# An attention layer with routed experts: results scattered back by token, expert tiles spaced wider, a denser mix, reciprocals in pieces

### What is the reference?

```
xn = layernorm(x)                         # x: 4 x 2048 x 256, float32
q, k, v = split(xn @ W_qkv.T + b_qkv)     # 16 heads of 16
probs = softmax(q @ k.T / 4 - slope[h] * |pos_q - pos_k|)
s = (probs @ v) @ W_out.T + b_out
scores = sigmoid(xn @ router.T)           # 8 experts; the better half of them by group, then the best 2
y[t] = sum over its 2 experts e of share[t, e] * (silu(xn @ w_gate[e]) * (xn @ w_up[e])) @ w_down[e]
g = silu(y + shared expert's output)
out = x + s * g
```

### What does the change do?

1. The expert tiles begin 12,600 columns apart and not 11,600. The tanh of a tile comes four chunks behind its gate matmuls (before: three), the gate product five (before: four), and the down matmuls lie at least 5,000 columns behind the gate's (before: 3,000).
2. The mix is placed from 358% and not from 336%; it still ends at 395%.
3. The result of a tile is stored by two indirect DMAs, each row at its token's own place (choice 0 and choice 1 apart; rows that belong to no token go behind them). The mix then reads four groups of 128 tokens at once with two plain DMAs of 512 KB, into two buffers (before: indirect DMAs of 128 KB for each group and choice, eight groups ahead).
4. The loads of a tile's weights and tokens and its stores wait for given chunks.
5. In the deliver stage the reciprocals of the last sums are computed in four pieces after blocks 4, 5, 6 and 7, and the check of them after block 7.

```diff
-FF_SIDES = (("turn", 0, 3), ("gate", 1, 1), ("down", 0, 3))
-FF_EACH = 11600
-FF_PARTS = {"turn": ("turn", 0), "take": ("turn", 1), "gate": ("gate", 0), "up": ("gate", 0), "tanh": ("gate", 3), "hid": ("gate", 4),
+FF_SIDES = (("turn", 0, 3), ("gate", 1, 1), ("down", 0, 5))
+FF_EACH = 12600
+FF_PARTS = {"turn": ("turn", 0), "take": ("turn", 1), "gate": ("gate", 0), "up": ("gate", 0), "tanh": ("gate", 4), "hid": ("gate", 5),
-MIX_FROM, MIX_TO = 336, 395
-PAIRS_AHEAD = 8
+MIX_FROM, MIX_TO = 358, 395
+PAIRS_AHEAD = 2
+PADDING = P
+PACE_W, PACE_XS, PACE_YS = 1500, (3300, 5100), (1500, 3300)

 ...
-        "tile_of": np.tile(np.arange(NBLK * TT, dtype=np.float32)[None], (P, 1)),
+        "tile_of": np.tile(PADDING / P + np.arange(2 * NBLK * TT, dtype=np.float32)[None], (P, 1)),

 ...
-    assert 100 * ENDS[FF_AT[-1]["down"] + 1] < (MIX_FROM - PAIRS_AHEAD) * BATCH
+    assert 100 * ENDS[FF_AT[-1]["down"] + 1] < (MIX_FROM - 4) * BATCH
-    fetch_at = lambda t, n: chunk_at(MIX_FIRST + (t - PAIRS_AHEAD) * MIX_GAP + n * MIX_GAP // 2)
+    after = lambda part, i, columns: min(NC, chunk_at(min(ENDS[FF_AT[i][part]] + columns, ENDS[-1])))
+    fetch_at = lambda j, n: chunk_at(MIX_FIRST + (TT * (j - PAIRS_AHEAD) + TT // 2 * n) * MIX_GAP)

 ...
+        back_of = r.sb("back_of", [P, 2, TILES_IN], I32)
-        fetched = early[:, 0:2 * PAIRS_AHEAD * D].rearrange("p (n k d) -> p n k d", k=2, d=D)
+        pairs = early[:, 0:2 * PAIRS_AHEAD * TT * D].rearrange("p (n k t d) -> p n k t d", k=2, t=TT, d=D)
-        tile_of = r.sb("tile_of", [P, NT])
-        high_int = r.sb("high_int", [P, 2, NT], I32)
+        tile_of = r.sb("tile_of", [P, 2 * NT])
+        high_int = low[:].bitcast(I32)

 ...
-        pairs = fetched
+        returned = keep["ys"][PADDING:PADDING + 2 * NBLK * TB, :].rearrange("(n j t p) d -> n j p t d", n=2, t=TT, p=P)

 ...
+                    if i > 1:
+                        pool.wait_ge(expd, after("turn", i - 2, PACE_W))
+                        if i > 1:
+                            pool.wait_ge(expd, after("turn", i - 2, PACE_XS[t]))
-                    dst = keep["ys"][i * TILE_IN:(i + 1) * TILE_IN, :].rearrange("(t p) d -> p t d", p=P)
-                    pool.dma_start(dst, ys[:, i % 2]).then_inc(ys_out[i % 2], 16)
-
-                def fetch(t):
-
-                    if t >= PAIRS_AHEAD:
-                        pool.wait_ge(mixed, t - PAIRS_AHEAD + 1)
+                    for t in range(2):
+                        pool.wait_ge(expd, after("down", i, PACE_YS[t]))
+                        nc.gpsimd.indirect_dma_start(keep["ys"], index(back_of[:, t, i:i + 1]), ys[:, i % 2, t, :], None).then_inc(ys_out[i % 2], 16)
+
+                def fetch(j):
+
+                    if j >= PAIRS_AHEAD:
+                        pool.wait_ge(mixed, TT * (j - PAIRS_AHEAD + 1))
-                        pool.wait_ge(expd, fetch_at(t, n))
-                        nc.gpsimd.indirect_dma_start(pairs[:, t % PAIRS_AHEAD, n, :], None, keep["ys"],
-                                                     index(keep["place"][:, n, t:t + 1])).then_inc(mix_in[t % PAIRS_AHEAD], 16)
+                        pool.wait_ge(expd, fetch_at(j, n))
+                        pool.dma_start(pairs[:, j % PAIRS_AHEAD, n], returned[n, j]).then_inc(mix_in[j % PAIRS_AHEAD], 16)

 ...
-                    pool.wait_ge(ys_out[n], 16 * (TILES_IN // 2))
-                for t in range(NBLK * TT):
-                    fetch(t)
+                    pool.wait_ge(ys_out[n], 32 * (TILES_IN // 2))
+                for j in range(NBLK):
+                    fetch(j)

 ...
-                    v.tensor_copy(row_of[:].rearrange("p t i -> p i t"), listed_rows.rearrange("p (i t) -> p i t", t=2)).then_inc(order_ready, 1)
+                    v.tensor_scalar(in_tile, places[:], float(P), float(PADDING + 2 * NBLK * TB), ALU.mult, ALU.add).then_inc(order_step, 1)
+                    dve.wait_ge(order_step, 3)
+                    v.tensor_scalar(in_tile, in_tile, lane[:], None, ALU.add).then_inc(order_step, 1)
+                    dve.wait_ge(order_step, 4)
+                    v.scalar_tensor_tensor(out=in_tile, in0=listed_rows, scalar=0.5, in1=in_tile, op0=ALU.is_lt, op1=ALU.mult).then_inc(order_step, 1)
+                    dve.wait_ge(order_step, 5)
+                    v.tensor_tensor(listed_rows, listed_rows, in_tile, ALU.add).then_inc(order_step, 1)
+                    dve.wait_ge(order_step, 6)
+                    v.tensor_copy(back_of[:].rearrange("p t i -> p i t"), listed_rows.rearrange("p (i t) -> p i t", t=2)).then_inc(order_step, 1)
+                    dve.wait_ge(order_step, 7)
+                    v.tensor_scalar(listed_rows, listed_rows, -float(PADDING), None, ALU.add).then_inc(order_step, 1)
+                    dve.wait_ge(order_step, 8)
+                    v.tensor_copy(row_of[:].rearrange("p t i -> p i t"), listed_rows.rearrange("p (i t) -> p i t", t=2)).then_inc(order_step, 1)
+                    dve.wait_ge(order_step, 9)
+                    v.tensor_scalar(row_of[:], row_of[:], NBLK * TB - 1, None, ALU.bitwise_and).then_inc(order_ready, 1)

 ...
-                        dve.wait_ge(ys_out[i % 2], 16 * (i // 2))
+                        dve.wait_ge(ys_out[i % 2], 32 * (i // 2))
-                    dve.wait_ge(mix_in[t % PAIRS_AHEAD], 32 * (t // PAIRS_AHEAD + 1))
+                    j, k = divmod(t, TT)
+                    if k == 0:
+                        dve.wait_ge(mix_in[j % PAIRS_AHEAD], 32 * (j // PAIRS_AHEAD + 1))
-                        v.scalar_tensor_tensor(out=acc, in0=pairs[:, t % PAIRS_AHEAD, n, :], scalar=keep["share"][:, n, t:t + 1], in1=acc,
+                        v.scalar_tensor_tensor(out=acc, in0=pairs[:, j % PAIRS_AHEAD, n, k, :], scalar=keep["share"][:, n, t:t + 1], in1=acc,

 ...
-                                                  tile_of[:, t:t + 1], ALU.is_equal, ALU.mult)
+                                                  tile_of[:, n * NT + t:n * NT + t + 1], ALU.is_equal, ALU.mult)

 ...
+                inverting = invert(dve, v, keep, B - 1)
-                        for _ in invert(dve, v, keep, B - 1):
-                            pass
+                    if j >= INVERT_AT:
+                        next(inverting, None)
+                    if j == CHECK_AT - 1:

 ...
-            "ys": scratch("ys", (SLOTS_IN, D), F32),
+            "ys": scratch("ys", (PADDING + 2 * NBLK * TB + SLOTS_IN, D), F32),

 ...
-                "place": pass_on("place", [P, 2, NBLK * TT], I32),

 ...
```

More of the change, by code:

```diff
@@ L1604, in route @@
                     yield
-                    at(v.tensor_copy(keep["place"][:], spot[:]))
-                    at(v.tensor_scalar(high_int[:], keep["place"][:], -P, None, ALU.bitwise_and))
-                    at(v.tensor_copy(high[:], high_int[:]))
+                    at(v.tensor_copy(high_int, spot[:]))
+                    at(v.tensor_scalar(high_int, high_int, -P, None, ALU.bitwise_and))
+                    at(v.tensor_copy(high[:], high_int))
                     yield
```

### Where does the old version spend its time?

The page is one execution under the profiler, slowest core; times in us unless marked ns, Lnnn a source line. Parts: engine busy times, 40 slices in busy tenths (PEclk is TensorE's granted clock), DMA queues, the critical chain, the costliest instruction groups (busy, mean ns, idle before and its releaser), DMA issues. The chain is left out here.

```text
span 1747.1 us, 40262 instructions
## 1 busy us (share of the span) xinstructions
PE 1564.9 (90%) x15533; PEld 732.0 (42%) x15533; DVE 1025.8 (59%) x2702; ACT 1429.4 (82%) x1822; POOL 505.0 (29%) x501
## 2 busy tenths in 40 slices
PE   5898997899999999898999999989988988888887
PEld 3565663233344444443444434434444432223365
DVE  7788767899644444445644544454445444666476
ACT  5788878988998888887888888878888889899821
POOL 1232330000123223222322223223222316676034
PEclk9999999999999999999999999999999999999998
DMA  6768773233455355544445555444445536565595
GB/s 203 270 197 260 264 223 87 65 104 86 115 165 140 114 138 146 134 131 128 121 121 134 144 141 138 137 124 140 119 119 146 146 94 155 151 161 154 154 332 170
DMA packets 198257, 265.27 MB, mean 152 GB/s; under 512 B 88481, under 2 KB 155473, under 8 KB 197809
## 3 DMA queue, kind: packets, MB, share of 16 engines
q1 hardware_dynamic: 165040, 171.40, 35.4%
q0 software_dynamic: 24576, 82.86, 15.6%
q10 hardware_dynamic: 8448, 8.39, 1.4%
HBM read 180.24 MB, written 90.46 MB: 155 GB/s over the span
## 5 line engine op out<-in xcount | busy, mean ns | idle before, releaser
L1409 ACT ACTIVATE probs_att<-SC_att 128x1024 f32<-128x1024 f32 (+10 forms) x1434 | 1185.7, 926 | 128.4 <-PE SC_att L1294 124.5
L1320 PE MATMUL O_att<-probs_att,V_att 128*32 128x512 f32 (+7 forms) x8168 | 646.7, 434 | 17.7 <-issue 9.4
L1436 DVE TENSOR_TENSOR probs_att<-probs_att,decay 128x128 f32<-128x128 f32 x1024 | 272.8, 288 | 407.3 <-ACT probs_att L1409 400.2
L1294 PE MATMUL SC_att<-Q,K_turned_att 64*128 64x512 f16 (+7 forms) x1967 | 335.8, 314 | 68.4 <-ACT probs_att L1409 53.7
L1294 PE MATMUL SC_att<-Q,K 64*128 64x512 f16 (+9 forms) x1836 | 315.5, 307 | 20.8 <-ACT probs_att L1409 16.1
L1320 PEld LDWEIGHTS O_att<-probs_att,V_att 128*32 128x32 f32 x8168 | 218.0, 111 | 261.9 <-issue 218.2
L1294 PEld LDWEIGHTS SC_att<-Q,K_turned_att 64*128 64x128 f16 x1967 | 105.6, 94 | 371.6 <-ACT probs_att L1409 283.6
L1250 POOL DMA_DIRECT2D ys<-ys_att x72 | 54.8, 761 | 557.8 <-DVE ys_att L1486 557.8
L1245 POOL DMA_INDIRECT x<-xn,row_of_att x144 | 137.4, 954 | 110.8 <-PE F_att L1350 84.6
L1294 PEld LDWEIGHTS SC_att<-Q,K 64*128 64x128 f16 (+1 forms) x1836 | 107.7, 95 | 122.2 <-ACT probs_att L1409 92.1
L1258 POOL DMA_INDIRECT x<-ys,place x128 | 125.8, 982 | 60.8 <-issue 21.6
(11 more groups left out here) (189 smaller groups left out, 1496.0 us busy)
## 6 DMA issues: line engine op xcount, KB each, us to landing
K<-k_stack SPq DMA_DIRECT2D x128, 256.0 KB
Q<-q_stack SPq DMA_DIRECT2D x128, 256.0 KB
ys<-ys_att POOLq DMA_DIRECT2D x72, 256.0 KB
x<-in_x SPq DMA_DIRECT2D x24, 512.0 KB, 6.7
k_stack<-inverse SPq DMA_DIRECT2D x96, 128.0 KB
q_stack<-inverse SPq DMA_DIRECT2D x96, 128.0 KB
xn<-x_tok SPq DMA_DIRECT2D x16, 512.0 KB, 6.4
values<-v_block_tok SPq DMA_DIRECT2D x16, 512.0 KB, 6.0
```

The source lines that it names most:

```text
L1294: mm = pe.matmul(SC[:, c % SLOTS, at:at + x1 - x0], K[par][side or 0][rows, k * P:(k + 1) * P], Q[par][rows, x0:x1], start=True, stop=True)
L1320: mm = pe.matmul(O[VW * g:VW * (g + 1), col:col + width * len(mine)], V[par][:, k, :], spans[:, j0:j0 + BPB * (len(mine) - 1) + 1:BPB, :], ...
L1409: nc.scalar.activation(probs[home][:, side + chunk.base:side + chunk.base + chunk.width], SC[:, c % SLOTS, start:start + chunk.width], ACT ...
L1436: v.tensor_tensor(diag, diag, decay[:, head_of(chunk.head), :], ALU.mult).then_inc(faded, 1)
```

### How fast was the old version?

| | |
|---|---|
| median of three runs | 1752.85 us |
| profiled execution, its own time | 1748.99 us |
| its span | 1747.1 us |
| TensorE busy | 1564.9 us (90%) |
| ScalarE busy | 1429.4 us (82%) |
| VectorE busy | 1025.8 us (59%) |
| GpSimd busy | 505.0 us (29%) |
| DMA, mean over the span | 152 GB/s |

### What was expected?

TensorE was taken to bound the attend stage while expert tiles run, ScalarE behind the last tile. 10 + 5 + 4 - 2 = 17 us gain gave 1736 us, 8 times in 10 between 1721 and 1756.

### Faster or slower?

New time over old: 1.0129, so slower.

The changed kernel took 1774.88 us (median of ten runs, 1769.55 to 1780.64), the kernel before 1751.85 us (ten runs, 1747.82 to 1757.71). The ratio is 1.0129, with a 95% interval from 1.0109 to 1.0149: the change made the kernel slower by 1.3%, about 23 us.

The account below looks back on a forecast made before the run.

Parts of the forecast that it names:

- spacing the tiles wider: Attend stage: at 93% busy TensorE, 12,600 columns take about 13.9 us, a tile now 13.1; gain about 10 us.
- the later down matmuls: Attend stage: down matmuls placed later lose most of their 13.3 us wait for the gate product; 5 us won.
- the reciprocals in pieces: Deliver stage: the block of reciprocals cost TensorE 8 us in all; splitting it wins 4 us.
- the denser mix: Attend stage: the same 61.9 us of VectorE in about 115 us instead of 185; 2 us off for late diagonal tiles.
- other waits take some back: 5 us won: Attend stage: of the 13.3 us the down matmuls waited, most can go, other waits return some, leaving 5 us.
- the pieces cost most of their own 6 us: Deliver stage: VectorE is nearly full, so of 8 us lost to the reciprocals only 4 us are won.
- the strongest way to a slower kernel: Mix: each of 16 plain loads 2 to 3 us late holds up VectorE, TensorE and ScalarE, about 40 us, making 1776 us.

### Why was the prediction wrong?

Forecast were 1736 us, faster by 17 us, from four terms: 10 us from spacing the tiles wider, 5 from the later down matmuls, 4 from the reciprocals in pieces, less 2 for the denser mix. Measured was 1774.88 us against 1751.85, slower by 23.

**The main cause: the tanh of each expert tile, placed one chunk later, left a wait that had hidden it.** The step "other waits take some back: 5 us won" priced the later places by TensorE's wait before the down matmuls. It had no term for ScalarE: that the tanh moves by a chunk was put at nothing, without a reason. That step failed; the move cost 18 to 21 us. While TensorE works on a tile's gate and up matmuls, ScalarE runs out of chunks and waits, wherever the tanh stands. With the tanh three chunks behind, it ran in that wait; with four it comes after the next exponential and takes its own time from ScalarE, 0.3 us a tile, while chunks are waiting. With the tanh and the gate product alone put back, the changed kernel took 1753.58 us and not 1774.88; with the tanh alone moved by that chunk, the kernel before took 1770.06 us and not 1752.27. The walk over the chunks took 1379.7 us before, 1398.4 after the change, 1393.5 with the tanh alone moved and 1375.5 with tanh and gate product put back. ScalarE's idle time before tanh and exponentials together was 171.0, 190.7, 189.2 and 169.1 us.

**The wider spacing, 10 us forecast, was worth almost nothing as it was placed.** With the tanh back, the wider spacing and the later down matmuls together were worth 2.5 us by the medians (1753.58 and 1756.07 us), where 15 were forecast. The estimate took over TensorE's busy share of 93% and came to 13.9 us a tile, before 13.1. That share did not hold: from 490 to 1400 us TensorE was busy for 845.64 of 910 us before (93%) and for 826.41 after (91%), and a tile took 14.3 us, (1505.7 - 488.9) / 71, with the tanh back 14.0. The later tanh explains the step from 14.0 to 14.3; the rest lies in the tiles' new places. At 12,600 columns 13 of the 72 were turned at the first step of a head, before 5. There VectorE first waits for the last sum of the head before, and TensorE waits for the turned tile: 18.0 us before the gate matmuls, before 8.9. With the tanh back and no tile turned at such a step (28 tiles moved for that), the attend stage took 12.5 us less, a tile 13.9 us with TensorE busy for 849.34 of 910 us (93%), and the kernel 1735.86 us, 0.9% faster than the kernel before. So two placements took the forecast gain away; how much of it is the spacing's is open, as the kernel before has 5 such tiles too and was not run without them. That the forecast of 1736 us was met by this other kernel is chance: its terms are not the ones forecast.

**The later down matmuls** did what was said: TensorE's wait for the gate product fell from 13.3 to 5.3 us. With tanh and gate product back it was 1.4 us. What this is worth in the kernel's time was not run apart from the spacing.

**The reciprocals in pieces, 4 us forecast as a gain, cost up to 4.** The deliver stage took 84.1 us and not 80.4. The step that the pieces cost most of their own 6 us and no more failed: it was assumed that a piece costs what it costs in one block. Each piece was put right behind the multiplication that releases GpSimd's addition, and three operations of 0.4 us took 2.46 to 2.57 us, ending within 0.3 us of GpSimd's. With the pieces between the two VectorE operations of a block they took 0.41 to 0.43 us and the stage 79.9 us, still only 0.5 less than before.

On this the Trainium skill, page "SBUF — State Buffer", section "Who interferes with whom", says that a VectorE instruction with two SBUF inputs and a GpSimd instruction that reads SBUF contend, and that the one issued second is blocked until the first is done. The traces agree: 2.57 us beside GpSimd's addition and 0.41 us clear of it, for the same operation.

TensorE shows what the pieces cost in all. In this part of the deliver stage it waited once before, for 5.71 us, and one block behind that took 6.20 us and not 3.72. After, it waited 1.31, 2.31 and 3.79 us, 7.41 in all, and two blocks took longer:

```profile
1711.95 1.01 PE L1818 MATMUL PER_del<-inverse,spread 48*128 48x512 bf16 x2 [2.31 <-DVE o_more_del L1854]
1712.89 6.48 PE L1827 MATMUL Y_del<-w_o,o_more_del 128*128 128x256 f32 x16
...
1727.34 0.60 PE L1818 MATMUL PER_del<-inverse,spread 48*128 48x512 bf16 x2 [3.79 <-DVE o L1854]
...
1728.11 5.41 PE L1827 MATMUL Y_del<-w_o,o 128*128 128x256 f32 x16
```

How much the slow blocks add differs by execution: with the same code here the stage took 84.1, 84.3 and 84.2 us in three profiles and 81.1 in a fourth, so the cost is 1 to 4 us.

**The denser mix and the plain loads** were the strongest way to a slower kernel in the forecast, with 2 to 3 us late for each of 16 blocks. They were not it: the mix waited 5.6 us for its loads in all, and with all tile places back but the new transfers and the mix kept, the walk over the chunks took 1378.4 us, before 1379.7. That the 1776 us of this way lie beside the measured 1774.88 is chance. The 2 us taken off for the denser mix do not show in that walk either.

### What carries over to other kernels?

Before a piece is moved in a program that interleaves streams, ask what its engine does at the old place: if it stands in front of something that must wait anyway, it is free there, and a wait shown before it is no loss. Add up all idle time of the engine that sets the pace, not the wait before one instruction. Count where the pieces land against the fixed events of the main stream (the start of a head, the release of another engine's work): here 13 landings on such an event cost TensorE 17.3 us of waiting, and without them the kernel's walk over its chunks was 12.5 us shorter, most of the 15 us that the wider spacing and the later down matmuls were to bring.

### What did the runs show of the hardware?

VectorE's operations with two inputs in SBUF that started behind GpSimd's addition were held until its end, even when they were a sixth as long: 0.41 us clear of it, 2.57 us beside it. A TENSOR_SCALAR with one tensor input was held too, 2.33 us and not 0.29, while the operations on 1024 columns with an input in PSUM took 1.22 us beside GpSimd as always.

TensorE's granted clock fell after short idle times in the deliver stage, but not in every profile. Windows of the kernel after (length, busy PE, PEld, DVE, ACT, POOL, granted clock, DMA share, GB/s):

```profile
1700.00:1712.00 12.00, 8.39 (x37) 6.11 (x36) 11.86 (x10) 3.17 (x3) 5.49 (x3) 0.99 1.07 373
1712.00:1720.00 8.00, 8.00 (x21) 5.26 (x22) 6.65 (x6) 1.06 (x1) 2.34 (x1) 0.59 0.90 320
```

TensorE had waited 1.31 and 2.31 us for VectorE between blocks; then the clock was 0.59 in the mean of the next 8 us, between the two levels of 1.2 and 2.4 GHz (0.5 and 1), and 16 matmuls took 6.48 us and not 3.72. After the third wait, 3.79 us, the clock was 0.72 from 1728 to 1734 us, and 16 matmuls took 5.41 us. In the kernel before one wait of 5.71 us was followed by one such slow block (6.20 us). The waits alone do not settle it: in the run with no tile turned at a head's start, whose deliver stage has the same code, waits of 1.31 and 2.31 us were followed by a granted clock of 1.00 and 16 matmuls in 3.72 us:

```profile
1676.00:1682.00 6.00, 4.13 (x18) 2.96 (x16) 5.90 (x5) 0.98 (x1) 2.35 (x1) 1.00 1.03 372
```
